# Two kernel-similarity layers through DRAM: row scales ahead of the sums on POOL, kernel copies where attention needs them, SP's reads and loads in another order

## The chip, the cores and the metric

The kernel runs on one core of one Trainium2 chip. The metric is the device time of one execution in microseconds (us). The engines are named as in the profile: PE multiplies matrices, DVE, ACT and POOL work on tiles element by element, and SP only issues DMA transfers.

## The reference

`x` has 32 batches of 256 x 512 numbers, `adj` is a 256 x 256 matrix. Four layers follow each other, each as `x = layernorm(x + layer(x))`. Layers 0 and 1 (attention, and a hop over `adj`) aren't touched by the change. Layers 2 and 3 are alike and differ in their weights:

```python
z_l = einsum('bnd,ed->bne', h, W_lang); z_g = einsum('bnd,ed->bne', h, W_grav); v = einsum('bnd,ed->bne', h, W_V)
zn  = z_l / maximum(norm(z_l), EPS)
A_l = maximum(einsum('bnd,bmd->bnm', zn, zn), 0) * not_eye
A_g = exp(-maximum(sq + sq.T - 2 * einsum('bnd,bmd->bnm', z_g, z_g), 0) / (2 * sigma * sigma)) * not_eye
K   = w_l * row_stochastic(A_l * adj) + (1 - w_l) * row_stochastic(A_g * adj)
out = einsum('bnd,ed->bne', einsum('bnm,bmd->bnd', K, v), W_O)
```

## The kernel before

Layers 2 and 3 work on pairs of batches: 16 pairs in each layer, 32 turns in all, one pair (`b` = 0 and 1) in each turn. The first 519 us are layers 0 and 1. Every engine has its own program, written out by hand; the engines wait for each other at semaphores, and an engine that waits does nothing that stands later in its program. Products run on float32r numbers, split into a high and a low part (`HI`, `LO`), three passes for a product.

In a turn PE does, in this order: 32 matmuls of the half Gram matrices (L1557, into `wide`), 24 of attention for the pair before (`k0` to `k3`, L1478 with `l_kT`, the kernel matrices K turned over), 48 of the values (`v0` to `v3`, L1478 with `l_wvo`), and 72 of the projections for the next pair (`l0 l2 l1 l3 g0 g2 g1 g3`, L1520 and L1524). Attention, values and projections go through four PSUM banks (`l_ring`), in turn: a product can start when the one four places ahead of it has left its bank. ACT takes the high part out (`high`, L1093), DVE the low part (`low`, L1209), and only DVE's instruction sets the bank free. So `l1` waits for the low part of `v2`, `g0` for that of `l0`, `g3` for that of `l3`.

Around this runs the making of K. DVE takes the diagonals out of the Gram halves; ACT copies the halves to `half`; DVE turns them in blocks of 32 (`half_transposed`, L1343) into `turned`; SP writes `turned` to DRAM and reads it back as `halfT`; POOL adds it to `half` (`whole_gram`, L1050). The norms go through DRAM too (`norm_rows`) and come back as `rows`. DVE then makes the two kernels from them (`scaled_adjacency` L1362, `cosines`, `gaussians`, `normalisers`, `combine`) and turns K (`kernel_transposed`, L1355), again into `turned`, which for `b` = 1 must wait until that of `b` = 0 is in DRAM. SP brings K through DRAM into `kT` (L985, L988), ACT makes its high part (`kernel_high`, L1129), POOL its low part (`kernel_low`, L1056), and attention can begin.

When attention of the pair before is done, DVE adds the residual `s` (`residual`, L1282) and takes the moments; POOL makes the row scales from them (`row_scales`, L1043 and L1045); ACT normalises (`normalise`, L1135); SP stores `s` and, when the store has landed, loads the next pair's rows into the same tile (L1004). Last, SP loads the blocks of `x` for the pair after the next (`load_blocks`, L93, four DMAs into `l_x_tr`), which DVE turns at the start of a turn.

One turn in 32, between the layers, also makes the next layer's weight products: its wait for `wv` and `woT` (`load_vo`) stands ahead of four products `o0` to `o3` (L1599).

Of the kernel before, what the change touches and what calls it, by code (L numbers as in the profile page):

```python
# [7 lines left out]
ALU = mybir.AluOpType  # L8
# [3 lines left out]
P = 128  # L12
# [788 lines left out]
def kernel_similarity_layers(nc, setup, operands, out):  # L801
# [10 lines left out]
    with ExitStack() as ctx:  # L812
# [79 lines left out]
        halfT_loaded = sem("halfT_loaded")  # L892
# [3 lines left out]
        rows_loaded = sem("rows_loaded")  # L896
        k_out = sem("k_out")
        kT_loaded = sem("kT_loaded")
# [62 lines left out]
        def _(sp):  # L961
# [68 lines left out]
        def _(pool):  # L1030
# [16 lines left out]
            def whole_gram(u, b):  # L1047
                pool.wait_ge(halfT_loaded, 16 * (B * u + b + 1))
# [15 lines left out]
            def turn(u, par, names, layer, ahead):  # L1064
# [19 lines left out]
            pairs(pool, turn)  # L1084
            for b in range(B):
                row_scales(LAYERS * PAIRS - 1, b)

        @block.scalar
        def _(act):
# [37 lines left out]
            def kernel_high(u, b):  # L1127
                act.wait_ge(kT_loaded, 16 * (B * u + b + 1))
# [9 lines left out]
            def turn(u, par, names, layer, ahead):  # L1138
# [32 lines left out]
                halves_out(1, 0)  # L1171
                halves_out(1, 1)
# [19 lines left out]
            pairs(act, turn)  # L1192
            for b in range(B):
# [3 lines left out]
        def _(dve):  # L1197
# [104 lines left out]
            def turn(u, par, names, layer, ahead):  # L1302
# [367 lines left out]
```

## Time and profile before

| | us |
|---|---|
| median of 3 runs | 2150.54 (2150.06 to 2153.7) |
| the profiled execution's own time | 2153.91 |
| its span | 2152.1 |
| PE busy | 1891.8 (88%) |
| DVE busy | 1545.1 (72%) |
| ACT busy | 903.2 (42%) |
| POOL busy | 861.5 (40%) |
| DMA queue, share of 16 engines | 46.9% |

The span runs from the first to the last instruction; the execution's own time is 1.8 us more. A busy share is a mean over layers that differ: PE is busy in 489 of the first 519 us, and in 610 of the 692 us from turn 1 to turn 14.

### The profile page before, as it was taken

Reading aid. Unit: us, or ns where it says so; the run is one execution under the profiler, and the core shown is the slowest. Engines: PE = TensorE matmul, PEld = TensorE weight load, DVE = VectorE, ACT = ScalarE, POOL = GpSimd, SP = SyncE. Lnnn points to the kernel's source line nnn. Section 1 sums busy time; section 2 is a strip of 40 time slices with the busy share of each in tenths; the row PEclk is TensorE's granted clock in tenths of the full one; section 3 lists DMA queues with packets and bytes.
Section 4 is the critical chain, followed back from the end, with each engine's and each line's share of the span. In section 5 each row is a group of like instructions: output and inputs, shape, how many; then the busy total and the mean of one; then the engine's idle time right before and its main releaser. Section 6 shows DMA issues by size and latency. Waiting matters only on the chain.

```text
span 2152.1 us, 32085 instructions
## 1 busy us (share of the span) xinstructions
PE 1891.8 (88%) x9048; PEld 1545.5 (72%) x9048; DVE 1545.1 (72%) x4440; ACT 903.2 (42%) x1914; POOL 861.5 (40%) x749
## 2 busy tenths in 40 slices
PE   6999999999888888888988887988888888888885
PEld 6999999977676666677776764767766777666664
DVE  6888888865676776677776663667766767777775
ACT  4777777753333333333333331333333333333332
POOL 5888888842232223233233320233332333322232
PEclk9999999999999999999999998999999999999997
DMA  2233333353555555454554543454454555455534
GB/s 90 98 108 116 117 117 117 123 165 91 120 138 133 141 135 132 127 122 125 130 142 125 151 123 98 111 133 122 122 131 124 143 122 153 128 142 136 134 110 122
DMA packets 440763, 270.00 MB, mean 125 GB/s; under 512 B 288363, under 2 KB 362859, under 8 KB 440716
## 3 DMA queue, kind: packets, MB, share of 16 engines
q1 hardware_dynamic: 440716, 269.43, 46.9%
q8 instruction: 22, 0.36, 0.1%
q14 instruction: 25, 0.20, 0.0%
HBM read 168.63 MB, written 100.73 MB: 125 GB/s over the span
## 4 chain that ended last, share of the span: by engine, by line
issue 22%; DMA 17%; SPq 15%; POOL 10%; PE 6%; ACT 5%; DVE 3%; POOLq 0%; ACTq 0%; DVEq 0%
SPq L93 10%; DMA out_x<-l_s 6%; POOL l_xT L1061 5%; DMA l_kT<-kernel_blocks 4%; SPq L985 3%; DMA half_blocks<-l_turned 3%; DMA kernel_blocks<-l_turned 3%; PE wide L1557 2%; ACT l_s L1135 2%; POOL l_kT L1056 2%; PE l_ring L1520 1%; PE l_ring L1503 1%; DMA norm_rows<-l_rn 1%; DMA l_halfT<-half_blocks 1%; PE l_ring L1524 1%
## 5 line engine op out<-in xcount | busy, mean ns | idle before, releaser
L1056 POOL TENSOR_TENSOR l_kT<-l_kT 128x512 fp32r<-128x512 f32 x64 | 81.8, 1279 | 708.5 <-ACT l_kT L1129 708.5
L1478 PE MATMUL l_ring<-l_wvo,l_xT 128*128 128x512 f32 x1536 | 353.4, 389 | 0.0
L1478 PEld LDWEIGHTS l_ring<-l_wvo,l_xT 128*128 128x128 f32 x1536 | 288.3, 188 | 59.9
L1520 PE MATMUL l_ring<-l_xT,l_wg 128*128 128x512 f32 x640 | 198.7, 445 | 134.8 <-DVE l_uT L1209 133.8
L1050 POOL TENSOR_TENSOR l_half<-l_half,l_halfT 128x1024 f32<-128x1024 f32 x64 | 156.3, 2443 | 393.1 <-DMA l_halfT<-half_blocks 393.1
L1209 DVE TENSOR_TENSOR l_uT<-l_ring,l_uT 128x512 fp32r<-128x512 f32 x256 | 167.2, 682 | 179.9 <-ACT l_uT L1093 176.5
L1520 PEld LDWEIGHTS l_ring<-l_xT,l_wg 128*128 128x128 f32 x640 | 125.4, 207 | 192.2 <-DVE l_uT L1209 168.7
L1557 PE MATMUL wide<-l_uT,l_xT 128*128 128x512 f32 x1024 | 252.5, 406 | 0.0
L1135 ACT ACTIVATE l_s<-l_s,l_nmr,l_rstd 128x512 f32<-128x512 f32 x128 | 97.0, 806 | 350.2 <-POOL l_nmr L1045 350.2
L1557 PEld LDWEIGHTS wide<-l_uT,l_xT 128*128 128x128 f32 x1024 | 205.9, 201 | 47.0
L1209 DVE TENSOR_TENSOR l_v<-l_ring,l_v 128x512 fp32r<-128x512 f32 x128 | 88.2, 689 | 191.8 <-ACT l_v L1093 188.4
L1520 PE MATMUL l_ring<-l_xT,l_wl 128*128 128x512 f32 x640 | 178.4, 410 | 51.5 <-DVE l_v L1209 51.2
L1093 ACT ACTIVATE l_uT<-l_ring 128x512 fp32r<-128x512 f32 x256 | 138.2, 594 | 157.8 <-PE l_ring L1524 157.8
L1478 PE MATMUL l_ring<-l_v,l_kT 128*128 128x512 f32 x768 | 181.5, 392 | 18.4 <-issue 17.8
L673 PE MATMUL wide<-a_y,a_e 128*128 128x258 f32 x1536 | 193.7, 285 | 0.4 <-POOL a_e L323 0.4
L673 PEld LDWEIGHTS wide<-a_y,a_e 128*128 128x128 f32 x1536 | 189.3, 191 | 0.7 <-POOL a_e L323 0.7
L1520 PEld LDWEIGHTS l_ring<-l_xT,l_wl 128*128 128x128 f32 x640 | 118.2, 192 | 95.8 <-DVE l_v L1209 72.9
L1129 ACT ACTIVATE l_kT<-l_kT 128x512 fp32r<-128x512 f32 x64 | 40.1, 626 | 343.0 <-DMA l_kT<-kernel_blocks 343.0
L1478 PEld LDWEIGHTS l_ring<-l_v,l_kT 128*128 128x128 f32 x768 | 145.3, 189 | 49.6 <-issue 18.2
L1061 POOL TENSOR_TENSOR l_xT<-l_x_tr,l_xT 128x512 fp32r<-128x512 f32 x128 | 163.2, 1297 | 43.2 <-ACT l_xT L1114 43.2
L323 POOL TENSOR_TENSOR a_e<-a_e,a_e 128x512 fp32r<-128x512 f32 x128 | 161.5, 1298 | 13.0 <-ACT a_e L384 13.0
L1524 PE MATMUL l_ring<-l_xT,l_wg 128*128 128x512 f32 x512 | 158.7, 438 | 0.0
(146 smaller groups left out, 3475.2 us busy)
## 6 DMA issues: line engine op xcount, KB each, us to landing
l_x_tr<-out_x SPq DMA_DIRECT2D x128, 256.0 KB, 5.0
half_blocks<-l_turned SPq DMA_DIRECT2D x256, 128.0 KB, 2.9
l_halfT<-half_blocks SPq DMA_DIRECT2D x64, 512.0 KB, 4.3
l_s<-out_x SPq DMA_DIRECT2D x32, 1024.0 KB, 5.3
out_x<-l_s SPq DMA_DIRECT2D x64, 512.0 KB, 4.3
a_x_in<-in_x SPq DMA_DIRECT2D x32, 512.0 KB, 3.2
a_x_res<-in_x SPq DMA_DIRECT2D x32, 512.0 KB, 4.1
out_x<-a_yout SPq DMA_DIRECT2D x32, 512.0 KB, 2.8
```

Source lines behind the costliest of these rows:

```text
L93: sp.dma_start(self.x_tr[rows].rearrange("p t (i a) -> p t i a", a=BLOCK), pair_blocks(self.out, pair, self.BATCHES, quarter)).then_inc(se ...
L323: nc.gpsimd.tensor_tensor(e2[par][:, LO, c], e[:, c], e2[par][:, HI, c].bitcast(F32), ALU.subtract).then_inc(e_lo, 1)
L673: ins = nc.tensor.matmul(agg[:, i, 0:YW], e2[par][:, l, c, i * P:(i + 1) * P], y2[par][:, r, c, 0:YW], start=(c == 0 and (l, r) == PASSES[0]),
L1050: nc.gpsimd.tensor_tensor(whole, whole, halfT[:, b].rearrange("p q x t -> p x q t"), ALU.add).then_inc(gram_whole, 1)
L1061: nc.gpsimd.tensor_tensor(xT2[par][:, LO, t], x_tr[:, t], xT2[par][:, HI, t].bitcast(F32), ALU.subtract).then_inc(xT_ready, 1)
L1093: nc.scalar.activation(target(name, par)[HI], ring[:, order.bank(name)], ACT.Copy).then_inc(hi_ready, 1)
L1135: nc.scalar.activation(s[:, i], s[:, i], ACT.Identity, bias=nmr[:, i:i + 1], scale=rstd[:, i:i + 1]).then_inc(y_ready, 1)
L1209: nc.vector.tensor_tensor(lo, ring[:, order.bank(name)], hi.bitcast(F32), ALU.subtract).then_inc(ring_free, 1)
L1478: ins = nc.tensor.matmul(ring[:, bank], lhs(l, k), rhs(r, k), start=(n == 0), stop=(n == 3 * len(ks) - 1))
L1520: nc.tensor.matmul(ring[:, bank], w[:, h, k, of], xT[:, HI, k], start=(k == COLUMNS[j][0] and h == HI), stop=False)
L1524: ins = nc.tensor.matmul(ring[:, bank], whole, xT[:, LO, k], start=False, stop=(k == ND - 1))
L1557: ins = nc.tensor.matmul(gram[:, i], xT2[par][:, HI, k, i * P:(i + 1) * P], uT2[:, r, k, :, b * C:(b + 1) * C], start=(k == LATEST[0] and ...
```

## The change

Six things change, all in layers 2 and 3:

1. SP: the four steps of `swap_half` are separate functions and are issued in another order. The blocks of `b` = 1 go out ahead of the read of `rows` for `b` = 0; `norms_out` and `norms_back` of `b` = 1 stand behind `half_back`; `load_blocks` stands ahead of `norms_back(u, 1)`, the stores and the load of `s`.
2. SP: `load_vo` stands between the two `swap_kernel`.
3. POOL: `row_scales(u - 1, 0)` stands ahead of `whole_gram(u, 0)`; `whole_gram` is two instructions of half the size, and those who wait for it wait for both; `kernel_low` of `b` = 1 moves into the next turn, behind `norms(u, 0)`.
4. ACT: `kernel_high(u, 0)` stands behind all copies out of the ring; `kernel_high` of `b` = 1 moves into the next turn, ahead of the last `halves_out`.
5. DVE: `half_transposed(1)` stands between the two residuals of `b` = 0.
6. `halfT_loaded`, `rows_loaded` and `kT_loaded` are one semaphore for each `b`, so that the counts fit the new order.

```diff
-                for b in range(B):
-                    swap_half(u, b)
+                half_blocks_out(u, 0)
+                norms_out(u, 0)
+                half_back(u, 0)
+                half_blocks_out(u, 1)
+                norms_back(u, 0)
+                half_back(u, 1)
+                norms_out(u, 1)
+                if following is not None:
+                    sp.wait_ge(xT_ready, ND * u + 2 * ND)
+                    operands.load_blocks(sp, following)
+                norms_back(u, 1)
                 if previous is not None:
                     for b in range(B):
                         store(u - 1, previous, b)
                     sp.wait_ge(y_stored, START + 16 * B * u)
                 sp.dma_start(s[:], pair_rows(pair)).then_inc(xres_loaded, 16)
-                if following is not None:
-                    sp.wait_ge(xT_ready, ND * u + 2 * ND)
-                    operands.load_blocks(sp, following)
-                for b in range(B):
-                    swap_kernel(u, b)
+                swap_kernel(u, 0)
                 if "b3" in names:
                     sp.wait_ge(ring_free, order.filled("b3"))
                     operands.load_vo(sp, layer + 1)
+                swap_kernel(u, 1)
...
             def whole_gram(u, b):
-                nc.gpsimd.tensor_tensor(whole, whole, halfT[:, b].rearrange("p q x t -> p x q t"),
-                                        ALU.add).then_inc(gram_whole, 1)
+                other, each = halfT[:, b].rearrange("p q x t -> p x q t"), NC * 2 * NC // 2
+                for part in range(2):
+                    of = slice(each * part, each * (part + 1))
+                    nc.gpsimd.tensor_tensor(whole[:, of], whole[:, of], other[:, of], ALU.add).then_inc(gram_whole, 1)
...
                 norms(u, 0)
+                if before:
+                    kernel_low(u - 1, 1)
...
                 norms(u, 1)
+                if before:
+                    row_scales(u - 1, 0)
                 whole_gram(u, 0)
                 if before:
-                    row_scales(u - 1, 0)
                     row_scales(u - 1, 1)
                 whole_gram(u, 1)
                 kernel_low(u, 0)
-                kernel_low(u, 1)
...
                 halves_out(1, 0)
+                if before:
+                    kernel_high(u - 1, 1)
                 halves_out(1, 1)
...
-                highs("l0", "l2", "l1")
+                highs("l0", "l2", "l1", "l3", "o0", "o1", "o2", "o3", "g0", "g2", "g1", "g3")
                 kernel_high(u, 0)
-                highs("l3", "o0", "o1", "o2", "o3", "g0", "g2", "g1", "g3")
-                kernel_high(u, 1)
...
                     residual(u - 1, 0, order)
+                half_transposed(1)
+                if before:
                     residual(u - 1, 1, order)
-                half_transposed(1)
-                if before:
                     row_moments(u - 1, 0)
```

What stands on SP's queue in the last but one turn of a layer, before the change, from the read of `rows` for `b` = 0 to the last read of K (`L971` writes the half blocks, `L974` the norms, `L977` reads `halfT`, `L979` reads `rows`, `L992` stores, `L93` loads the blocks of `x`, `L985` and `L988` bring K through DRAM):

```order
L979 DMA l_rows<-norm_rows 128x256
L971 DMA half_blocks<-l_turned 32x4x256 x4
L974 DMA norm_rows<-l_rn 128x2
L977 DMA l_halfT<-half_blocks 128x1024
L979 DMA l_rows<-norm_rows 128x256
L992 DMA out_x<-l_s 128x2x512 x2
L1004 DMA l_s<-out_x 128x4x512
L93 DMA l_x_tr<-out_x 32x64x32 x4
L985 DMA kernel_blocks<-l_turned 32x4x128 x4
L988 DMA l_kT<-kernel_blocks 128x512
L985 DMA kernel_blocks<-l_turned 32x4x128 x4
L988 DMA l_kT<-kernel_blocks 128x512
```

The same stretch after it (`L976` the norms, `L981` `halfT`, the `L985` of `norm_rows` now the read of `rows`, `L998` the stores, `L1020` the load of `s`, `L991` and `L994` the kernel):

```order
L971 DMA half_blocks<-l_turned 32x4x256 x4
L985 DMA l_rows<-norm_rows 128x256
L981 DMA l_halfT<-half_blocks 128x1024
L976 DMA norm_rows<-l_rn 128x2
L93 DMA l_x_tr<-out_x 32x64x32 x4
L985 DMA l_rows<-norm_rows 128x256
L998 DMA out_x<-l_s 128x2x512 x2
L1020 DMA l_s<-out_x 128x4x512
L991 DMA kernel_blocks<-l_turned 32x4x128 x4
L994 DMA l_kT<-kernel_blocks 128x512
L991 DMA kernel_blocks<-l_turned 32x4x128 x4
L994 DMA l_kT<-kernel_blocks 128x512
```

The half blocks of `b` = 1 have moved up past the read of `rows`, and `l_x_tr` stands ahead of the stores and of `l_s`, no longer right ahead of the kernel blocks.

On ACT, the second half of turn 1 and its end, before (`l_uT` are the projections, `l_kT` the kernel's high part, `l_s` the normalised rows):

```order
L1135 ACTIVATE l_s<-l_s,l_nmr,l_rstd 128x512 x2
L1093 ACTIVATE l_v<-l_ring 128x512
L1161 ACTIVATE l_t_g<-l_half,l_inv_s 128x256 x2
L1135 ACTIVATE l_s<-l_s,l_nmr,l_rstd 128x512 x2
L1093 ACTIVATE l_v<-l_ring 128x512 x2
L1161 ACTIVATE l_t_g<-l_half,l_inv_s 128x256 x2
L1093 ACTIVATE l_v<-l_ring 128x512
L1093 ACTIVATE l_uT<-l_ring 128x512 x3
L1129 ACTIVATE l_kT<-l_kT 128x512
L1093 ACTIVATE l_uT<-l_ring 128x512 x5
L1129 ACTIVATE l_kT<-l_kT 128x512
```

And after, in the same turn, from the kernel copy of the pair before on:

```order
L1146 ACTIVATE l_kT<-l_kT 128x512
L1170 ACTIVATE l_half<-wide 128x256
L1171 ACTIVATE l_half<-wide,l_nsq 128x256
L1152 ACTIVATE l_s<-l_s,l_nmr,l_rstd 128x512 x2
L1110 ACTIVATE l_v<-l_ring 128x512
L1178 ACTIVATE l_t_g<-l_half,l_inv_s 128x256 x2
L1152 ACTIVATE l_s<-l_s,l_nmr,l_rstd 128x512 x2
L1110 ACTIVATE l_v<-l_ring 128x512 x2
L1178 ACTIVATE l_t_g<-l_half,l_inv_s 128x256 x2
L1110 ACTIVATE l_v<-l_ring 128x512
L1110 ACTIVATE l_uT<-l_ring 128x512 x8
L1146 ACTIVATE l_kT<-l_kT 128x512
```

The first copy of `l_kT` no longer stands between the third and the fourth projection, and the one of `b` = 1 comes in the middle of the next turn's Gram halves.

On POOL, turn 1 before (`l_xT_0` the low part of x, `l_rn` the norms, `l_half` the sums with what was read back, `l_rstd` and `l_nmr` the row scales, `l_kT` the kernel's low part):

```order
L1061 TENSOR_TENSOR l_xT_0<-l_x_tr,l_xT_0 128x512 x2
L1038 TENSOR_TENSOR l_rn<-l_sqm,l_expo 128x2
L1061 TENSOR_TENSOR l_xT_0<-l_x_tr,l_xT_0 128x512 x2
L1038 TENSOR_TENSOR l_rn<-l_sqm,l_expo 128x2
L1050 TENSOR_TENSOR l_half<-l_half,l_halfT 128x1024
L1043 TENSOR_TENSOR l_rstd<-l_ve,l_expo 128x2
L1045 TENSOR_TENSOR l_nmr<-l_nmean,l_rstd 128x2
L1043 TENSOR_TENSOR l_rstd<-l_ve,l_expo 128x2
L1045 TENSOR_TENSOR l_nmr<-l_nmean,l_rstd 128x2
L1050 TENSOR_TENSOR l_half<-l_half,l_halfT 128x1024
L1056 TENSOR_TENSOR l_kT<-l_kT 128x512 x2
```

And after:

```order
L1075 TENSOR_TENSOR l_xT_0<-l_x_tr,l_xT_0 128x512 x2
L1050 TENSOR_TENSOR l_rn<-l_sqm,l_expo 128x2
L1070 TENSOR_TENSOR l_kT<-l_kT 128x512
L1075 TENSOR_TENSOR l_xT_0<-l_x_tr,l_xT_0 128x512 x2
L1050 TENSOR_TENSOR l_rn<-l_sqm,l_expo 128x2
L1055 TENSOR_TENSOR l_rstd<-l_ve,l_expo 128x2
L1057 TENSOR_TENSOR l_nmr<-l_nmean,l_rstd 128x2
L1065 TENSOR_TENSOR l_half<-l_half,l_halfT 128x512 x2
L1055 TENSOR_TENSOR l_rstd<-l_ve,l_expo 128x2
L1057 TENSOR_TENSOR l_nmr<-l_nmean,l_rstd 128x2
L1065 TENSOR_TENSOR l_half<-l_half,l_halfT 128x512 x2
L1070 TENSOR_TENSOR l_kT<-l_kT 128x512
```

The first pair `l_rstd`, `l_nmr` has moved ahead of the first sum, each sum is two instructions of 512 columns, and one of the two `l_kT` comes a turn later, ahead of half of the `l_xT_0`.

## Rows read from the trace of the kernel before

**Rows 1.** windows of three stretches, PE's L1557 alone (count, granted clock)
```profile
566.60:1259.05 692.45, 112.88 (x448) 92.18 (x448) 0.94 0.53 133
1259.05:1353.90 94.85, 7.46 (x32) 6.03 (x32) 0.89 0.34 92
1353.90:2047.90 694.00, 109.89 (x448) 89.66 (x449) 0.95 0.52 132
```

**Rows 2.** timeline of PE, turn 11 (start, us, what, idle before)
```profile
1061.50 7.45 PE L1557 MATMUL wide<-l_uT,l_xT 128*128 128x512 f32 x32
1074.23 11.04 PE L1478 MATMUL l_ring<-l_wvo,l_xT 128*128 128x512 f32 x48
1085.11 1.52 PE L1520 MATMUL l_ring<-l_xT,l_wl 128*128 128x512 f32 x6
1090.86 1.67 PE L1520 MATMUL l_ring<-l_xT,l_wl 128*128 128x512 f32 x6 [1.51 <-DVE l_v L1209]
1096.11 1.66 PE L1520 MATMUL l_ring<-l_xT,l_wg 128*128 128x512 f32 x6 [0.69 <-DVE l_uT L1209]
1106.43 2.08 PE L1520 MATMUL l_ring<-l_xT,l_wg 128*128 128x512 f32 x4 [3.35 <-DVE l_uT L1209]
```

**Rows 3.** windows in turn 11, all engines (granted clock behind POOL)
```profile
1072.00:1103.00 31.00, 28.77 (x123) 22.37 (x121) 24.78 (x69) 8.14 (x15) 6.57 (x6) 1.00 0.70 170
1106.00:1112.00 6.00, 5.57 (x13) 4.43 (x14) 3.29 (x6) 2.22 (x5) 1.07 (x2) 0.50 0.18 44
```

**Rows 4.** timeline of ACT in turn 11
```profile
1081.22 1.52 ACT L1135 ACTIVATE l_s<-l_s,l_nmr,l_rstd 128x512 f32<-128x512 f32 x2 [10.88 <-POOL l_nmr L1045]
1104.53 0.63 ACT L1129 ACTIVATE l_kT<-l_kT 128x512 fp32r<-128x512 f32 x1 [10.43 <-DMA l_kT<-kernel_blocks]
1105.07 2.04 ACT L1093 ACTIVATE l_uT<-l_ring 128x512 fp32r<-128x512 f32 x4
```

**Rows 5.** timeline of POOL, then of DVE, in turn 11
```profile
1077.86 2.40 POOL L1050 TENSOR_TENSOR l_half<-l_half,l_halfT 128x1024 f32<-128x1024 f32 x1 [6.81 <-DMA l_halfT<-half_blocks]
1086.75 2.48 POOL L1050 TENSOR_TENSOR l_half<-l_half,l_halfT 128x1024 f32<-128x1024 f32 x1 [4.65 <-DMA l_halfT<-half_blocks]
...
1086.56 2.96 DVE L1362 TENSOR_TENSOR l_t_l<-l_rows,l_adj_off 128x256 f32<-128x256 f32 x2
1095.98 0.74 DVE L1362 TENSOR_TENSOR l_t_l<-l_rows,l_adj_off 128x256 f32<-128x256 f32 x2
1102.18 0.77 DVE L1355 STREAM_TRANSPOSE l_turned<-l_t_l 128x256 f32<-128x256 f32 x2 [0.40 <-DMA kernel_blocks<-l_turned]
```

**Rows 6.** timeline of SP's DMA issues, turn 11 (start, us)
```profile
1072.83 0.34 SPq L977 DMA_DIRECT2D l_halfT<-half_blocks  x1
1076.10 2.33 SPq L971 DMA_DIRECT2D half_blocks<-l_turned  x4
1082.75 0.34 SPq L977 DMA_DIRECT2D l_halfT<-half_blocks  x1
1090.40 7.45 SPq L93 DMA_DIRECT2D l_x_tr<-out_x  x4
1097.97 2.81 SPq L985 DMA_DIRECT2D kernel_blocks<-l_turned  x4
1102.10 0.34 SPq L988 DMA_DIRECT2D l_kT<-kernel_blocks  x1
```

**Rows 7.** the page: low copies (busy, mean ns); DMA issue, us to landing
```profile
L1209 DVE TENSOR_TENSOR l_uT<-l_ring,l_uT 128x512 fp32r<-128x512 f32 x256 | 167.2, 682 | 179.9 <-ACT l_uT L1093 176.5
...
l_x_tr<-out_x SPq DMA_DIRECT2D x128, 256.0 KB, 5.0
```

**Rows 8.** timelines of DVE, SP and PE, turn 15
```profile
1306.83 0.41 DVE L1220 TENSOR_TENSOR l_wg<-l_ring,l_wg 128x256 fp32r<-128x256 f32 x1
...
1321.40 0.51 SPq L88 DMA_DIRECT2D l_stage_b<-in_woT  x1
...
1329.65 16.25 PE L1599 MATMUL l_ring<-l_stage_b,l_stage_a 128*128 128x512 f32 x32 [14.95 <-DMA l_stage_b<-in_woT]
```

More of the change, by code:

```diff
@@ L891, in kernel_similarity_layers @@
         half_out = sem("half_out")
-        halfT_loaded = sem("halfT_loaded")
+        halfT_loaded = [sem(f"halfT_loaded{b}") for b in range(B)]
         half_turned = sem("half_turned")
@@ L895, in kernel_similarity_layers @@
         rn_out = sem("rn_out")
-        rows_loaded = sem("rows_loaded")
+        rows_loaded = [sem(f"rows_loaded{b}") for b in range(B)]
         k_out = sem("k_out")
-        kT_loaded = sem("kT_loaded")
+        kT_loaded = [sem(f"kT_loaded{b}") for b in range(B)]
         k_turned = sem("k_turned")
@@ L965, in _, with half_blocks_out @@
             operands.load_z(sp, 1)
-            def swap_half(u, b):
+            def half_blocks_out(u, b):
                 sp.wait_ge(half_turned, BC * (B * u + b + 1))
@@ L972, in swap_half, with norms_out @@
                                  turned[of].rearrange("s (r x) -> s r x", r=P // BLOCK)).then_inc(half_out, 16)
+            def norms_out(u, b):
                 sp.wait_ge(rn_ready, B * u + b + 1)
@@ L975, in swap_half, with half_back, norms_back @@
                              rn[:, NC * b:NC * (b + 1)]).then_inc(rn_out, 16)
+            def half_back(u, b):
                 sp.wait_ge(half_out, BLOCK_LOADS * (B * u + b + 1))
-                sp.dma_start(halfT[:, b].rearrange("p q x t -> p (q x t)"), half_dram[b]).then_inc(halfT_loaded, 16)
+                sp.dma_start(halfT[:, b].rearrange("p q x t -> p (q x t)"), half_dram[b]).then_inc(halfT_loaded[b], 16)
+            def norms_back(u, b):
                 sp.wait_ge(rn_out, 16 * (B * u + b + 1))
-                sp.dma_start(rows[:, b], rn_dram[b].partition_broadcast(P)).then_inc(rows_loaded, 16)
+                sp.dma_start(rows[:, b], rn_dram[b].partition_broadcast(P)).then_inc(rows_loaded[b], 16)
             def swap_kernel(u, b):
@@ L987, in swap_kernel @@
                 sp.wait_ge(k_out, BLOCK_LOADS * (B * u + b + 1))
-                sp.dma_start(kT[:, b].rearrange("p q x t -> p (q x t)"), k_dram[b]).then_inc(kT_loaded, 16)
+                sp.dma_start(kT[:, b].rearrange("p q x t -> p (q x t)"), k_dram[b]).then_inc(kT_loaded[b], 16)
             def store(before, pair, b):
@@ L1084, in _ @@
             pairs(pool, turn)
+            kernel_low(LAYERS * PAIRS - 1, 1)
             for b in range(B):
@@ L1127, in kernel_high @@
             def kernel_high(u, b):
-                act.wait_ge(kT_loaded, 16 * (B * u + b + 1))
+                act.wait_ge(kT_loaded[b], 16 * (u + 1))
                 nc.scalar.activation(kT2[:, HI, b].rearrange("p m (c q t) -> p (m c) q t", q=P // BLOCK, t=BLOCK),
@@ L1157, in exps @@
                 def exps(b):
-                    act.wait_ge(gram_whole, B * u + b + 1)
+                    act.wait_ge(gram_whole, 2 * (B * u + b + 1))
                     for i in range(NC * b, NC * (b + 1)):
@@ L1192, in _ @@
             pairs(act, turn)
+            kernel_high(LAYERS * PAIRS - 1, 1)
             for b in range(B):
@@ L1358, in scaled_adjacency @@
                 def scaled_adjacency(b):
-                    dve.wait_ge(rows_loaded, 16 * (B * u + b + 1))
+                    dve.wait_ge(rows_loaded[b], 16 * (u + 1))
                     for c in range(NC):
@@ L1367, in cosines @@
                 def cosines(b):
-                    dve.wait_ge(gram_whole, B * u + b + 1)
+                    dve.wait_ge(gram_whole, 2 * (B * u + b + 1))
                     for i in range(NC * b, NC * (b + 1)):
@@ L1426, in turn @@
                     residual(u - 1, 0, order)
-                    residual(u - 1, 1, order)
                 half_transposed(1)
                 if before:
+                    residual(u - 1, 1, order)
                     row_moments(u - 1, 0)
```

2 lines of the change are left out of this document (1 added, 1 removed).

## The prediction

> **What bounds the kernel now.** Layers 2 and 3 are a row of like turns, so I read the time of a turn first. The windows over the two stretches of ordinary turns hold 448 matmuls of L1557 each, 14 turns at 32, in 692.45 and 694.00 us [rows 1]: 1386.45 / 28 = 49.5 us a turn. Next comes PE's timeline of turn 11, which starts at 1061.50 (I call that T). Its 48 matmuls of the values run from 1074.23 to 1085.11, 0.2267 us each [rows 2], and a turn has 32 + 24 + 48 + 72 = 176 of them: 39.9 us. Nothing of the change alters these. So 9.6 us of a turn are PE standing or running slowly. The timeline names the places: 1.51 us ahead of `l1`, 0.69 ahead of `g0`, 3.35 ahead of `g3` [rows 2]. The granted clock is 1.00 from 1072 to 1103, through the first two, and 0.50 (1.2 GHz) in the 6 us behind the third [rows 3], which costs 3.0 us. Together 8.55, and turn 11 took about 48.5.
>
> Who makes PE wait is read on the others. ACT stands 10.43 us for K of `b` = 0 to come through DRAM, copies it at 1104.53, and only then takes four projections out, from 1105.07 on [rows 4]; the first of them is `l3`, whose bank `g3` needs. The wait ahead of `l1` is that for `v2`: ACT had stood 10.88 us for the row scales [rows 4], which POOL makes behind its sum of 1077.86 to 1080.26 [rows 5], and then for the second sum. Behind both stands SP's queue: `halfT` of `b` = 1 issued at 1082.75, K of `b` = 0 read at 1102.10 [rows 6]. DVE isn't the bound as a whole, but its program from 1086.56 to 1102.95 is one unbroken chain [rows 5].
>
> **ACT's order.** With the copy of K behind all projections, `l3` leaves its bank when PE has made it. What is late next is DVE: the low part of `l3` stands behind the turning of K for `b` = 1, which waited 0.40 for the kernel blocks and ended at 1102.18 + 0.77 = T + 41.4 [rows 5]. A low copy is 0.68 us [rows 7]. This edit alone would bring `g3` from T + 44.9 to T + 42.1. The copy and the low part of K cost nothing where they go: attention of `b` = 0 starts at T + 7.3 (32 matmuls), and that of `b` = 1 2.7 us later.
>
> **SP's order.** The blocks of `b` = 0 had landed when `halfT` was issued at 1072.83 = T + 11.3 [rows 6]. DVE now turns the halves of `b` = 1 right then; two turns of 0.77 [rows 5] for the double width, so to T + 12.9. Issue 2.33 [rows 6], to T + 15.2. From issue to landing the row gives 1082.75 - 1078.43 = 4.3 us for these blocks, with the read of `rows` ahead of them in the queue, and 1102.10 - 1100.78 = 1.3 us for the half-sized kernel blocks [rows 6]; these are the bounds. I take 3.8, near the upper one, since `halfT` of `b` = 0 is still in flight: T + 19.0 against T + 21.25 before. From there to the read of K the queue holds the same issues and waits as before, 1102.10 - 1082.75 = 19.35 us, and `norm_rows`, under 0.5: T + 38.9 (36.4 to 39.4). Before it was T + 40.6. That the blocks of `x` (7.45 us of issuing [rows 6]) now go out first only turns the sequence round: the store comes later, and SP still waits for it to land before the load of `s`.
>
> **POOL's and DVE's order.** POOL's first sum ends at T + 18.8 and ACT's row scales came 0.96 later [rows 4, 5]. Now those of `b` = 0 come ahead of it, so `v0` is copied out without a wait. Those of `b` = 1 still come behind: with 0.4 for the second instruction T + 20.2, two rows normalised 1.5 [rows 4], a high copy 0.5 (2.04 / 4 [rows 4]) and a low one 0.7 [rows 7]: `v1` is free at T + 23.0, and before it was just ahead of 1086.56 = T + 25.1. From there DVE's chain to the end of turned K is 1102.95 - 1086.56 = 16.4 us, less 0.4 of waiting and 2.2 that the next paragraph prices, 13.8. `v2` lies early in it, before `l1` is due at T + 27.7, so the 1.51 us go.
>
> The 2.2 us are a row: two multiplications of L1362 took 2.96 us while POOL's sum ran (1086.75 to 1089.23), and 0.74 when POOL was idle [rows 5]. With the sum in two halves DVE may get in between them, which leaves 1.1 us of it; if not, all 2.2 stay. I take the middle, 1.7. DVE would be through at T + 23.0 + 13.8 + 1.7 = T + 38.5.
>
> The Trainium skill (SBUF — State Buffer, on who interferes with whom) says that DVE with two SBUF inputs and GpSimd share a port pair, and that whichever starts first holds it for the whole instruction. By that rule the half-sized sum would hold DVE for at most half as long, 1.1 us, and DVE would be through at T + 37.9 in place of T + 38.5.
>
> **The sum.** DVE's last turning of K needs the kernel blocks of `b` = 0 out of `turned`, at T + 38.9: it ends at T + 39.7, `l3` is free at T + 40.4. PE, with 0.5 us lost at `g0` and `g1` (0.69 before [rows 2]), would reach `g3` (8 matmuls ahead of the end) at 39.9 - 1.8 + 0.5 = T + 38.6. It waits 1.8 and ends the turn at T + 42.2. I price the clock at nothing, since waits of 1.51 and 0.69 left it at 1.00 [rows 2, 3]; if 1.8 us is enough to lose it, 3.0 us a turn are added. So 49.5 - 42.2 = 7.3 us in 28 turns: 205 us.
>
> Turn 15, between the layers, is priced by itself. PE stood 14.95 us for the weights, from 1314.7; they were issued at 1321.40, 8.25 ahead of PE's start. Bank `b3` was free at 1307.24 [rows 8]. Now they are issued then: 1307.3 + 0.5 + 8.25 = 1316.1, a wait of 1.4, so 13.5 saved, and with half of an ordinary turn's gain 17 us. Turn 0, turn 30 and the last turn with its tail have parts of the same waits; I put 4 us to each, 12 us.
>
> 205 + 17 + 12 = 234. The profiled execution took 2153.9, 3.4 more than the median of the runs: 1920 against its own time, **1917 us** for the runs.
>
> **The rivals.** *PE never waits*: the half blocks land after 1.3 us and DVE gets in between POOL's halves. A turn is then 40.4, 255 us in 28 turns, and 1864 us in the end. Against it stands that DVE's chain alone reaches T + 37.9.
>
> *The rows of the norms come late*: `rows` of `b` = 1 is now issued behind the blocks of `x`, at about T + 27.5. Each of those takes 5.0 us to land [rows 7]. DVE needs `rows` at about T + 32. If it must queue behind them and they are slowed by `halfT`, it lands at T + 34, everything behind it is 2 us later, a turn is 44.2, and the time 28 x 5.3 + 17 + 8 = 173 less: 1977 us. The Trainium skill (DMA: Bandwidth & Descriptors, HWDGE ordering) says that descriptors are consumed in ring order on each engine, which speaks for such a queue.
>
> *The SP queue stays late*: nothing is gained in landing, or the kernel blocks wait behind the 1 MB of `s` right ahead of them, and `g3` waits 3.5 us with the halved clock behind it. A turn is 39.9 + 0.5 + 3.5 + 3.0 = 46.9; 73 + 17 + 8 = 98 less, 2052 us.
>
> *The next turn pays, and more*: ACT stands for K of `b` = 1 with `halves_out` and all of the values behind it, and POOL with two `x_low`. By the sum K of `b` = 1 is turned at T + 39.7 and lands some 6 us later (1104.53 - 1097.97 = 6.6 for the other [rows 4, 6]), T' + 4 of the next turn, while ACT comes to it at about T' + 7. Each us past T' + 7 is a us of the turn; past T' + 14 the kernel is slower than before. At T' + 15 it gives 2180 us. For it speaks only that SP has all of it in one queue.
>
> *It does nothing*: SP's queue was the period in itself, and the waits only change their names: 2150. Against it: the queue from the first `halfT` to the first K is 29.3 of the turn's 48.5 us (1072.83 to 1102.10 [rows 6]).
>
> **Chances.** The forecast (turns of 41 to 43.5 us) 0.53; rows late 0.15; SP late 0.15; PE never waits 0.08; slower 0.06; nothing 0.03. Out of 1862 to 2045 lie the last two cases and half of SP late and of PE never waiting, 0.2 in all. A measurement of this kernel tells 0.2% (4 us) from no change. Faster 0.92, same 0.02, slower 0.06.
>
> **What would show it.** Turns (starts of L1557) of 42 us; no wait ahead of `l1`; one below 2 us ahead of `g3`, for a low part of L1209 behind the turned K and no longer behind ACT's copy of K; a granted clock of 1.00 within the layers; `halfT` of `b` = 1 issued at T + 19 and K of `b` = 0 at T + 39; `o0` waiting 1 to 2 us. I'm wrong if the wait ahead of `g3` stays over 3 us with the clock at 0.50 behind it, if L1362 of `b` = 1 waits for `rows`, or if attention waits for `l_kT`.

## Result and the profile after

The changed kernel takes 2034.0 us (median of 4 runs, 2029.7 to 2037.2) against 2150.3 of the kernel before: a ratio of 0.947, with an interval of 0.942 to 0.952. It is faster, but the gain is 116 us where 234 were forecast. The time lies inside the range, closer to the rival in which SP's queue stays late (2052 us) than to the forecast (1917 us).

The windows over the two stretches of ordinary turns, L1575 alone (the line of the half Gram matrices now; columns as in [rows 1]):

```profile
566.60:1213.90 647.30, 110.19 (x448) 89.91 (x448) 0.97 0.56 142
1213.90:1287.60 73.70, 7.54 (x32) 6.12 (x32) 1.00 0.44 122
1287.60:1934.50 646.90, 108.47 (x448) 88.09 (x448) 0.97 0.56 142
```

28 turns in 1294.2 us are 46.2 us a turn, against 49.5 in [rows 1]: 3.3 us less, 92 us in all, where 7.3 us a turn were forecast. Turn 15 takes 73.7 us in place of 94.85 and gives 21 more. PE's timeline of turn 10, its first and its last products:

```profile
983.78 8.24 PE L1575 MATMUL wide<-l_uT,l_xT 128*128 128x512 f32 x32
997.30 11.04 PE L1496 MATMUL l_ring<-l_wvo,l_xT 128*128 128x512 f32 x48
1008.18 1.52 PE L1538 MATMUL l_ring<-l_xT,l_wl 128*128 128x512 f32 x6
...
1020.61 1.67 PE L1538 MATMUL l_ring<-l_xT,l_wg 128*128 128x512 f32 x6
1026.30 1.96 PE L1538 MATMUL l_ring<-l_xT,l_wg 128*128 128x512 f32 x4 [3.09 <-DVE l_uT L1227]
1029.76 0.46 PE L1575 MATMUL wide<-l_uT,l_xT 128*128 128x512 f32 x1
```

T is 983.78. The wait of 1.51 us ahead of `l1` [rows 2] is gone, and so is that ahead of `g0`. The one ahead of `g3` is 3.09 us (the median over the 28 turns is 3.1, and was 3.6 before), hardly less than the 3.35 of before, and the granted clock behind it is again below full:

```profile
983.78:1023.20 39.42, 39.39 (x169) 31.87 (x167) 30.31 (x96) 17.31 (x33) 15.80 (x16) 0.98 0.59 145
...
1026.30:1029.70 3.40, 3.40 (x8) 2.72 (x9) 1.74 (x3) 0.00 (x0) 0.00 (x0) 0.52 0.43 122
...
1026.30:1032.00 5.70, 5.70 (x18) 4.58 (x19) 3.11 (x6) 1.14 (x3) 0.81 (x1) 0.70 0.44 119
```

5.7 us at 0.70 cost 1.7 us (5.70 x 0.30). What DVE waited for is another thing than before:

```profile
1006.72 0.69 DVE L1227 TENSOR_TENSOR l_v<-l_ring,l_v 128x512 fp32r<-128x512 f32 x1 [3.56 <-ACT l_v L1110]
1007.33 1.85 DVE L1380 TENSOR_TENSOR l_t_l<-l_rows,l_adj_off 128x256 f32<-128x256 f32 x2
...
1016.05 0.76 DVE L1380 TENSOR_TENSOR l_t_l<-l_rows,l_adj_off 128x256 f32<-128x256 f32 x2 [0.33 <-DMA l_rows<-norm_rows]
...
1024.90 0.77 DVE L1373 STREAM_TRANSPOSE l_turned<-l_t_l 128x256 f32<-128x256 f32 x2 [3.03 <-DMA kernel_blocks<-l_turned]
```

ACT has taken `l3` out long before. DVE has K of `b` = 1 ready at 1021.87 (1024.90 - 3.03), but can't turn it: the kernel blocks of `b` = 0 are still being read from `turned`. SP's DMA issues show since when:

```profile
997.17 1.77 SPq L971 DMA_DIRECT2D half_blocks<-l_turned  x4
999.05 0.38 SPq L985 DMA_DIRECT2D l_rows<-norm_rows  x1
1002.67 0.34 SPq L981 DMA_DIRECT2D l_halfT<-half_blocks  x1
1003.06 0.42 SPq L976 DMA_DIRECT2D norm_rows<-l_rn  x1
1003.77 7.86 SPq L93 DMA_DIRECT2D l_x_tr<-out_x  x4
1011.74 1.56 SPq L985 DMA_DIRECT2D l_rows<-norm_rows  x1
1013.60 1.05 SPq L998 DMA_DIRECT2D out_x<-l_s  x2
1018.79 0.39 SPq L1020 DMA_DIRECT2D l_s<-out_x  x1
1019.30 1.93 SPq L991 DMA_DIRECT2D kernel_blocks<-l_turned  x4
1024.82 0.34 SPq L994 DMA_DIRECT2D l_kT<-kernel_blocks  x1
```

`halfT` of `b` = 1 is issued at 1002.67 = T + 18.9. K of `b` = 0 is read at 1024.82 = T + 41.0, the same 41 as before (T + 40.6 [rows 6]). From the last issue of the kernel blocks (1019.30 + 1.93 = 1021.23) it takes 3.6 us to the read, and it took 1.3 in [rows 6]. What stands differently is what is ahead in the queue: the load of `s`, 1 MB, issued at 1018.79.

Turn 10 is one of the milder turns. By the medians over the 28 turns it takes 23.2 us from `halfT` of `b` = 1 to the read of K, where it took 19.1 before, and DVE waits 1.4 us for `rows` of `b` = 1, where turn 10 shows 0.33.

### The profile page after: what moved, and what is told of

Same layout as the page of the kernel before. It is cut to its first block, busy times and chain, and to the rows that moved or that the text cites. A ratio compares the mean times of both kernels' runs of the same rounds, so it can differ in the third digit from the quotient of the medians.

```text
span 2034.0 us, 32149 instructions
## 1 busy us (share of the span) xinstructions
PE 1852.1 (91%) x9048; PEld 1529.1 (75%) x9048; DVE 1505.8 (74%) x4440; ACT 925.7 (46%) x1914; POOL 873.0 (43%) x813
## 4 chain that ended last, share of the span: by engine, by line
DMA 22%; SPq 22%; PE 19%; DVE 7%; issue 5%; ACT 1%; DVEq 0%; POOL 0%; ACTq 0%; POOLq 0%
SPq L93 12%; DMA half_blocks<-l_turned 9%; PE wide L1575 8%; DMA out_x<-l_s 6%; DMA kernel_blocks<-l_turned 6%; SPq L971 3%; DVE l_turned L1361 3%; PE l_ring L1538 3%; PE l_ring L1542 3%; SPq L985 2%; SPq L991 2%; PE l_ring L1496 2%; PE l_ring L1521 1%; DVE l_uT L1227 1%; SPq L998 1%
## 5 line engine op out<-in xcount | busy, mean ns | idle before, releaser
L1110 ACT ACTIVATE l_uT<-l_ring 128x512 fp32r<-128x512 f32 x256 | 152.1, 597 | 489.0 <-PE l_ring L1542 489.0
L1538 PE MATMUL l_ring<-l_xT,l_wg 128*128 128x512 f32 x640 | 189.8, 429 | 119.8 <-DVE l_uT L1227 119.2
L1538 PEld LDWEIGHTS l_ring<-l_xT,l_wg 128*128 128x128 f32 x640 | 118.8, 198 | 180.0 <-DVE l_uT L1227 158.7
L1575 PE MATMUL wide<-l_uT,l_xT 128*128 128x512 f32 x1024 | 248.5, 402 | 0.0
L1575 PEld LDWEIGHTS wide<-l_uT,l_xT 128*128 128x128 f32 x1024 | 202.2, 197 | 44.8
L1065 POOL TENSOR_TENSOR l_half<-l_half,l_halfT 128x512 f32<-128x512 f32 x128 | 167.1, 1327 | 90.8 <-DMA l_halfT<-half_blocks 90.8
L1538 PE MATMUL l_ring<-l_xT,l_wl 128*128 128x512 f32 x640 | 167.2, 391 | 1.8 <-DVE l_v L1227 1.8
L1542 PE MATMUL l_ring<-l_xT,l_wg 128*128 128x512 f32 x512 | 152.0, 423 | 0.0
L1542 PE MATMUL l_ring<-l_xT,l_wl 128*128 128x512 f32 x512 | 136.9, 389 | 0.0
```

The source lines that it names most:

```text
L1065: nc.gpsimd.tensor_tensor(whole[:, of], whole[:, of], other[:, of], ALU.add).then_inc(gram_whole, 1)
L1110: nc.scalar.activation(target(name, par)[HI], ring[:, order.bank(name)], ACT.Copy).then_inc(hi_ready, 1)
L1538: nc.tensor.matmul(ring[:, bank], w[:, h, k, of], xT[:, HI, k], start=(k == COLUMNS[j][0] and h == HI), stop=False)
L1542: ins = nc.tensor.matmul(ring[:, bank], whole, xT[:, LO, k], start=False, stop=(k == ND - 1))
L1575: ins = nc.tensor.matmul(gram[:, i], xT2[par][:, HI, k, i * P:(i + 1) * P], uT2[:, r, k, :, b * C:(b + 1) * C], start=(k == LATEST[0] and ...
```

## Experiments

The theory with which I went to the chip: the kernel blocks queue behind `s`. Before, the 7.5 us of issuing the blocks of x stood between the two, and `s` landed unseen. Rivals: the wait for the stores to land makes them late; DVE's own chain is what `g3` waits for; POOL's and DVE's order carries the gain. The runs were made in four sets, each on one chip with the kernel before beside it, which took 2150, 2201, 2172 and 2172 us; so only ratios to it are compared. The turns compare only roughly: those of the changed kernel are 46.2 us in one set and 47.3 in another. "To read" is the time from the last issue of the kernel blocks of `b` = 0 to the read of K, "read" when that is in the turn, both as medians over the turns of the trace; "turn" is the mean of turns 1 to 14.

| kernel | ratio (interval) | turn, us | to read, us | read |
|---|---|---|---|---|
| before | 1 | 49.5 | 1.3 | T + 41.5 |
| changed | 0.947 (0.942 to 0.952) | 46.2 | 3.6 | T + 41.6 |
| changed_again | 0.947 (0.943 to 0.951) | 47.3 | 3.7 | T + 42.5 |
| s_behind_k0 | 0.893 (0.890 to 0.897) | 43.8 | 1.3 | T + 39.9 |
| stores_behind_k0 | 0.895 (0.891 to 0.899) | 43.7 | 1.7 | T + 35.2 |
| old_sp | 0.939 (0.936 to 0.943) | 46.6 | 1.3 | T + 42.6 |
| x_between | 0.965 (0.961 to 0.969) | 48.6 | 1.3 | T + 43.5 |
| old_act | 0.997 (0.995 to 0.999) | 51.6 | 3.6 | T + 43.4 |
| rows_early | 0.921 (0.916 to 0.926) | 45.2 | 3.6 | T + 40.5 |
| rows_early_s_behind | 0.878 (0.875 to 0.881) | 41.4 | 1.3 | T + 37.2 |
| best_one_sum | 0.877 (0.874 to 0.881) | 41.5 | 1.3 | T + 37.5 |
| best_old_scales | 0.902 (0.898 to 0.906) | 43.4 | 1.3 | T + 37.3 |
| old_scales | 0.951 (0.947 to 0.956) | 47.1 | 3.6 | T + 42.8 |
| weights_late | 0.954 (0.951 to 0.958) | 46.7 | 3.7 | T + 42.7 |

**The load of s behind K.**

```diff
-            def swap_kernel(u, b):
+            def swap_kernel(u, b, stored=False):
                 sp.wait_ge(k_turned, BC * u + NC * (b + 1))
+                if stored:
+                    sp.wait_ge(y_stored, START + 16 * B * u)
...
-                    sp.wait_ge(y_stored, START + 16 * B * u)
+                swap_kernel(u, 0, previous is not None)
                 sp.dma_start(s[:], pair_rows(pair)).then_inc(xres_loaded, 16)
-                swap_kernel(u, 0)
```

The wait for the stores has moved into `swap_kernel`, and so stays ahead of the kernel blocks.

> The changed kernel, with the load of s issued behind the write and the read of K of b = 0 instead of ahead of them. SP still waits for the stores to land before it writes the kernel blocks, so these are issued when they are now. Theory (the kernel blocks queue behind the 1 MB of s): from the last issue of the kernel blocks to the read of K it takes 1.3 to 2 us instead of 3.6, DVE's wait ahead of L1373 of b = 1 falls from 3.0 to about 1, PE's wait ahead of g3 from 3.1 to about 1 us and with it the halved clock goes: turns of 43 us in place of 46.2, about 1945 us. Rival (the wait for the stores to land is what makes them late, the queue costs nothing): turns stay within 0.5 us of 46.2, about 2034 us.

It took 0.893. SP's issues of turn 10 of this kernel:

```profile
980.07 9.27 SPq L93 DMA_DIRECT2D l_x_tr<-out_x  x4
989.46 1.53 SPq L985 DMA_DIRECT2D l_rows<-norm_rows  x1
991.29 1.05 SPq L1000 DMA_DIRECT2D out_x<-l_s  x2
996.57 1.80 SPq L993 DMA_DIRECT2D kernel_blocks<-l_turned  x4
999.69 0.34 SPq L996 DMA_DIRECT2D l_kT<-kernel_blocks  x1
1000.22 0.40 SPq L1022 DMA_DIRECT2D l_s<-out_x  x1
1000.74 2.02 SPq L993 DMA_DIRECT2D kernel_blocks<-l_turned  x4
1006.40 0.34 SPq L996 DMA_DIRECT2D l_kT<-kernel_blocks  x1
```

The stores, the wait for them and the kernel blocks follow as before, but from the last issue (996.57 + 1.80) to the read it is 1.3 us now. The K of `b` = 1, which stands behind `s` in this kernel, has inherited the longer way (1000.74 + 2.02 to 1006.40: 3.6 us) and nobody waits for it. The theory holds: the ratio falls by 5.4 points, 1.2 more than the expectation gave (1945 of 2150 is 0.905), though the turns of 43.8 us are a little longer than the 43 expected. DVE's wait for the kernel blocks isn't 1 us but gone in nearly every turn, and so is PE's wait ahead of `g3`. What PE still waits for is DVE, and DVE for the rows of the norms:

```profile
950.88 0.76 DVE L1381 TENSOR_TENSOR l_t_l<-l_rows,l_adj_off 128x256 f32<-128x256 f32 x2 [3.27 <-DMA l_rows<-norm_rows]
...
993.94 0.76 DVE L1381 TENSOR_TENSOR l_t_l<-l_rows,l_adj_off 128x256 f32<-128x256 f32 x2 [1.77 <-DMA l_rows<-norm_rows]
```

Over the 28 turns this wait has a median of 2.5 us.

**The stores behind K too.**

```diff
+                swap_kernel(u, 0)
                 if previous is not None:
                     for b in range(B):
                         store(u - 1, previous, b)
                     sp.wait_ge(y_stored, START + 16 * B * u)
                 sp.dma_start(s[:], pair_rows(pair)).then_inc(xres_loaded, 16)
-                swap_kernel(u, 0)
```

> The changed kernel, with the stores, the wait for them and the load of s all behind the write and the read of K of b = 0. Theory: the kernel blocks go out as soon as they are turned, at T + 32 to 33, no wait of DVE on them is left, PE waits less than 1 us ahead of g3, turns of 41 us, about 1890 us. If both the queue behind s and the wait for the stores count, this is 1 to 2 us a turn below the run with the load of s alone moved. Rival (DVE's own chain of K of b = 1 is what g3 waits for): turns of 43 us or more, over 1945 us.

K is read 4.7 us earlier still, and the ratio doesn't move (0.895). So the 1890 us expected here were wrong: once the queue behind `s` is gone, K of `b` = 0 is in time, and the rows are next.

**SP's order of before**, with all other edits kept (the diff is the SP part of the change, reversed, but for `load_vo`).

> The changed kernel with SP's order of before (load_blocks behind the load of s, the rows of b = 0 ahead of the half blocks of b = 1), the load of the weights left in its new place. Theory: the kernel blocks land at about T + 40.6, as before, no later than they do now (T + 41), so SP's new order gives nothing and this stays at 2034, between 2020 and 2055 us. Rival (the new order is worth the 2.2 us a turn that the prediction gave it): 62 us more, about 2095 us.

0.939, in another set than the changed kernel's 0.947, and the two intervals just touch. By the ratio it is a little below the range expected (2020 of 2150 is 0.940). SP's new order has given nothing, and perhaps has taken 0.8%. It reads `halfT` earlier and lets the kernel blocks leave `turned` when they did before.

**The blocks of x between s and K.**

```diff
-                if following is not None:
-                    sp.wait_ge(xT_ready, ND * u + 2 * ND)
-                    operands.load_blocks(sp, following)
                 norms_back(u, 1)
...
                 sp.dma_start(s[:], pair_rows(pair)).then_inc(xres_loaded, 16)
+                if following is not None:
+                    sp.wait_ge(xT_ready, ND * u + 2 * ND)
+                    operands.load_blocks(sp, following)
                 swap_kernel(u, 0)
```

> The changed kernel with load_blocks back between the load of s and K of b = 0, all else of the new order kept. Theory (it was the 7.5 to 9 us of issuing the blocks of x, between s and the kernel blocks, that let s land unseen before; the new place of load_blocks took that cover off): from the last issue of the kernel blocks to the read of K 1.3 to 1.5 us again; DVE's wait for kernel_blocks falls from 3.0 to 1 us or less; a ratio of 0.91 to 0.93. Rival (the queue is as long wherever the blocks of x stand): 0.947.

One of the three forecasts came. The way to the read is 1.3 us again, so the cover is what I took it for. But DVE's wait for the kernel blocks, expected to fall to 1 us or less, grew to 6.2 (median), and the ratio is 0.965 where 0.91 to 0.93 were expected: the kernel is slower than the changed one. A wait of DVE's and the issues of SP ahead of it say why:

```profile
922.18 0.34 SPq L981 DMA_DIRECT2D l_halfT<-half_blocks  x1
922.57 0.42 SPq L976 DMA_DIRECT2D norm_rows<-l_rn  x1
927.11 0.32 SPq L985 DMA_DIRECT2D l_rows<-norm_rows  x1
927.73 1.05 SPq L998 DMA_DIRECT2D out_x<-l_s  x2
934.18 0.40 SPq L1016 DMA_DIRECT2D l_s<-out_x  x1
934.86 7.66 SPq L93 DMA_DIRECT2D l_x_tr<-out_x  x4
942.63 3.35 SPq L991 DMA_DIRECT2D kernel_blocks<-l_turned  x4
947.31 0.34 SPq L994 DMA_DIRECT2D l_kT<-kernel_blocks  x1
...
947.39 0.77 DVE L1373 STREAM_TRANSPOSE l_turned<-l_t_l 128x256 f32<-128x256 f32 x2 [6.49 <-DMA kernel_blocks<-l_turned]
```

Between the write of the norms at 922.57 and their read at 927.11 SP stands 4 us with nothing to issue. In the changed kernel `load_blocks` fills just this time. The blocks of x can cover one of the two waits, and the change moved them from the one to the other. Behind `s` they also keep the kernel blocks back: these are first issued at T + 39.4 (median), and at T + 36.3 in the changed kernel.

**ACT's copy of K between l1 and l3 again.**

```diff
-                highs("l0", "l2", "l1", "l3", "o0", "o1", "o2", "o3", "g0", "g2", "g1", "g3")
+                highs("l0", "l2", "l1")
                 kernel_high(u, 0)
+                highs("l3", "o0", "o1", "o2", "o3", "g0", "g2", "g1", "g3")
```

> The changed kernel with ACT's copy of K of b = 0 back between l1 and l3. Theory: l3 leaves its bank only when K of b = 0 has come through DRAM, some 3 us later than now; the wait ahead of g3 is 5 to 6 us and turns are 49 us: about 2110 us, so that this one move carries most of the gain. Rival (the gain comes from POOL's and DVE's order): under 2060 us.

0.997: with this undone, all else of the change together is worth 0.3%. PE's wait ahead of `g3` in turn 11 of it is 6.44 us, since ACT stands for K with `l3` behind it:

```profile
1129.97 2.07 PE L1539 MATMUL l_ring<-l_xT,l_wg 128*128 128x512 f32 x4 [6.44 <-DVE l_uT L1228]
...
1112.08 0.60 ACT L1110 ACTIVATE l_uT<-l_ring 128x512 fp32r<-128x512 f32 x1 [1.67 <-PE l_ring L1543]
1128.07 0.63 ACT L1146 ACTIVATE l_kT<-l_kT 128x512 fp32r<-128x512 f32 x1 [15.39 <-DMA l_kT<-kernel_blocks]
```

The size was underrated: I had expected 3 to 4 points, it is 5. And the 0.3% are a balance. Turn 15 of this run still takes 74.2 us in place of some 95, which is 0.9% of the time; so its ordinary turns must be longer than those of the kernel before, by some 0.5 us each (an estimate from 0.9% less 0.3% of 2201 us in 28 turns; the kernel before has no trace on this chip). That it is SP's new order which costs this, as `old_sp` suggests, wasn't shown. Nor was ACT's edit run alone on the kernel before.

**The rows of the norms early**, alone and with `s` behind K.

```diff
                 norms_back(u, 0)
+                norms_out(u, 1)
                 half_back(u, 1)
-                norms_out(u, 1)
+                norms_back(u, 1)
...
                     operands.load_blocks(sp, following)
-                norms_back(u, 1)
```

> The changed kernel with the norms of b = 1 written ahead of half_back and read back ahead of load_blocks, and the load of s where it is, ahead of K of b = 0. Theory (the kernel blocks behind s set the wait ahead of g3; rows only matter once these are gone): DVE's wait for rows goes, that for kernel_blocks grows by as much or nearly, and the ratio is 0.93 to 0.95. Rival (rows are the bound): 0.90 or less, as much as both edits together gave less the 0.893 of the other.

> The load of s behind K of b = 0, and in addition the norms of b = 1 written ahead of half_back and read back (rows) ahead of load_blocks. Theory (with the kernel blocks no longer behind s, DVE's wait of 1 to 2.5 us for rows of b = 1 is next): that wait goes, PE's waits ahead of g1 and g3 fall from 1.7 to below 0.7 us a turn, and the ratio to the kernel before is 0.87 to 0.88 in place of 0.893. Rival (SP now stands 3 to 4 us for the norms to land ahead of load_blocks, and everything behind it is later by that): the ratio is 0.90 or more.

Together 0.878, as expected, and no run is faster (`best_one_sum` is level with it): 1907 us where the kernel before takes 2172. Alone it is 0.921: more than the theory gave (0.93 to 0.95), and less than the rival (0.90 or less). DVE's wait for `rows` is gone, but that for the kernel blocks hasn't grown by as much, as the theory said: it fell from 3.0 to 2.4 us (medians). The edit does a second thing: K of `b` = 0 is read 1.1 us earlier in the turn, as SP holds less. With the norms' read ahead of them, the blocks of x take SP 6.2 us to issue where they take 8.7 in the changed kernel, and the read itself 0.3 where it takes 1.4 (medians). Which of the two effects carries how much was not taken apart. The two timelines of both edits together, first of PE in turn 11 of `rows_early_s_behind`, from start to start 40.8 us:

```profile
977.07 7.42 PE L1576 MATMUL wide<-l_uT,l_xT 128*128 128x512 f32 x32
...
1017.91 1.29 PE L1576 MATMUL wide<-l_uT,l_xT 128*128 128x512 f32 x5
```

PE has no wait of 0.2 us or more in it, and the granted clock over turns 1 to 14 is 1.00:

```profile
562.80:1142.90 580.10, 103.84 (x448) 84.04 (x448) 1.00 0.69 157
```

SP in the same turn:

```profile
992.23 0.43 SPq L976 DMA_DIRECT2D norm_rows<-l_rn  x1
995.24 0.32 SPq L981 DMA_DIRECT2D l_halfT<-half_blocks  x1
998.57 0.32 SPq L985 DMA_DIRECT2D l_rows<-norm_rows  x1
999.19 6.26 SPq L93 DMA_DIRECT2D l_x_tr<-out_x  x4
1005.72 1.92 SPq L1000 DMA_DIRECT2D out_x<-l_s  x2
```

**POOL's order**, on the changed kernel and on the fastest.

```diff
-                if before:
-                    row_scales(u - 1, 0)
                 whole_gram(u, 0)
                 if before:
+                    row_scales(u - 1, 0)
                     row_scales(u - 1, 1)
```

> The changed kernel with the row scales of b = 0 behind the sum of b = 0 on POOL again. Theory (v0 and v1 are then taken out later, PE waits ahead of l1 and g0, but the wait ahead of g3 is set by the kernel blocks and swallows it): less than 1 us a turn more, within 25 us of the changed kernel. Rival (the scales carry part of the gain): 1.5 us a turn or 40 us and more.

> The fastest so far (load of s behind K of b = 0, rows ahead of load_blocks) with POOL's row scales of b = 0 behind the sum again. Theory (with the wait ahead of g3 gone, v0 and v1 taken out late show as a wait ahead of l1 or g0): 1 to 2 us a turn more, a ratio of 0.89 to 0.905 in place of 0.878. Rival (worth nothing here either): under 0.883.

Nothing that can be told on the changed kernel (0.951 against 0.947, the intervals overlap), 2.4 points on the fastest, where PE then waits ahead of `l1` and `g0`:

```profile
980.78 1.66 PE L1538 MATMUL l_ring<-l_xT,l_wl 128*128 128x512 f32 x6 [1.68 <-DVE l_v L1227]
...
986.03 1.65 PE L1538 MATMUL l_ring<-l_xT,l_wg 128*128 128x512 f32 x6 [0.69 <-DVE l_uT L1227]
```

A wait that is swallowed by a later one is worth nothing until that one is gone.

**The sum as one instruction**, on the fastest.

```diff
-                for part in range(2):
-                    of = slice(each * part, each * (part + 1))
-                    nc.gpsimd.tensor_tensor(whole[:, of], whole[:, of], other[:, of], ALU.add).then_inc(gram_whole, 1)
+                nc.gpsimd.tensor_tensor(whole, whole, other, ALU.add).then_inc(gram_whole, 2)
```

> The fastest so far with each of POOL's sums as one instruction of 1024 columns again. Theory (DVE is held by the sum for 2.2 us instead of 1.1): DVE's L1380 of b = 0 takes 2.5 to 3 us instead of 1.8, and PE waits 0.5 to 1 us a turn more: a ratio of 0.883 to 0.895. Rival (there is slack for it): within 0.003 of 0.878.

0.877: the split is worth nothing here, and I had expected up to 1.5 points. In this kernel POOL's second sum no longer falls on L1380's place, so that there is nothing for DVE to be held by. What the split does while they do meet was not measured by itself.

**The weights late, and the changed kernel again.**

```diff
-                if "b3" in names:
-                    sp.wait_ge(ring_free, order.filled("b3"))
-                    operands.load_vo(sp, layer + 1)
                 swap_kernel(u, 1)
+                if "b3" in names:
+                    sp.wait_ge(ring_free, order.filled("b3"))
+                    operands.load_vo(sp, layer + 1)
```

> The changed kernel with the load of the weights behind both kernels again, as before. Theory: PE stands about 14 us ahead of o0 once, with some 5 us of halved clock behind it, and the time is 15 to 21 us above the changed kernel. Rival (the shorter turn between the layers comes from the other edits): within 6 us of it.

> The changed kernel as it is, to stand beside the three others on the same chip. Theory and rival alike: 0.947 of the kernel before, and the wait from the last issue of the kernel blocks of b = 0 to the read of K about 3.6 us in each turn.

2073.6 against 2058.1 us on one chip: 15.5 us, with a wait of 14.52 us ahead of `o0` in place of 3.90. As expected. So 0.7 of the 5.3 points come from this line.

## Why the prediction was right or wrong

**The bound** was read rightly: the turn is set by the wait ahead of `g3` and the clock behind it. The fastest kernel, with both gone, has turns of 41.4 us.

**ACT's order** was right, and is what the change can't do without: with it undone 0.997 is left. SP's order (0.939) and POOL's (0.951) can each be undone and the gain stays; the place of the weights is worth 0.7 points of its own. Whether ACT's edit alone gives the rest was not run.

**SP up to halfT** was right: T + 19.0 forecast, T + 18.9 measured.

**SP from there to K is the step that failed.** "From there to the read of K the queue holds the same issues and waits as before, 19.35 us", and with the norms T + 38.9. It was 1024.82 - 1002.67 = 22.15 us, T + 41.0. By the medians over the 28 turns it is 23.2 us, against 19.1 before. I took the sum of a sequence to be the same in another order. It isn't: the kernel blocks took 2.3 us longer from their last issue to the read, because what was now ahead of them was `s` and no longer 7.5 us of issuing (`s_behind_k0` and `x_between` both bring back the 1.3 us). That the blocks of x "only turn the sequence round" was the sentence that hid it. In the same stretch they took 7.86 us to issue in place of 7.45, and the read of `rows` behind them 1.56, where the one for `b` = 0 took 0.38; shorter issues of the stores and the kernel blocks made up for these. In most turns they did not: the medians are 8.7 us in place of 7.3 for the blocks of x and 1.4 in place of 0.4 for the read, against 0.7 and 0.9 us less for the stores and the kernel blocks. The rival that SP stays late named this very mechanism, "the kernel blocks wait behind the 1 MB of `s` right ahead of them", and got 0.15. Its price for a turn was 46.9 us, and 46.2 was measured.

**The clock** was priced at nothing for a wait of 1.8 us. The wait was 3.09, and 1.7 us of clock came with it. Of the 4.0 us between 42.2 and 46.2, 2.1 are K's lateness and 1.7 are this, by turn 10. What a wait of 1.8 us there would have done to the clock, no run shows by itself. This was the sign named for being wrong: a wait over 3 us ahead of `g3`, and a granted clock near 0.50 behind it (0.52 over 3.4 us).

**POOL's and DVE's order**: `v1` was free at 1006.72 + 0.69 = T + 23.6 (T + 23.0 forecast), DVE's chain would have ended at T + 38.9 (T + 38.5). L1380 of `b` = 0 took 1.85 us for its two in place of 2.96 [rows 5], so of the 2.2 us 1.1 stayed. My 1.7 was too much. The Trainium skill (SBUF — State Buffer, on who interferes with whom) has it that whoever issues first gets the shared ports for the whole instruction, and 1.1 us was the bound by that rule; this row agrees. But the gain it was to bring, in `v0` and `v1`, lay under the wait ahead of `g3`.

**Rows late**, a rival with 0.15, held in part, and its sign for being wrong (L1362 of `b` = 1, now L1380, waits for `rows`) was seen. DVE waited for them 1.4 us (median; 0.33 in turn 10), and 2.5 in the kernel with `s` behind K. DVE's lateness by it lay under the wait ahead of `g3`. But the place of the norms' read also cost SP time ahead of K, and that was not hidden: `rows_early` gained 2.6 points with `s` still ahead of K.

**The next turn pays**, a rival with 0.06, did not come: of the ordinary turns only turn 16, right behind the turn between the layers, has waits of PE of 0.3 us or more in the first 30 us; one of them is its attention waiting 1.57 us for POOL's low part of K.

**Turn 15** gave 21 us, 17 were forecast: the wait ahead of `o0` is 0.91 us (1.4 forecast), which saves 14.0 us. The same 32 matmuls behind it took 14.00 us where they had taken 16.25 [rows 8]: the clock stayed at 1.00, and these 2.2 us were not priced.

```profile
1265.62 14.00 PE L1617 MATMUL l_ring<-l_stage_b,l_stage_a 128*128 128x512 f32 x32 [0.91 <-DMA l_stage_b<-in_woT]
```

**The sum**: of the 118.1 us between the two spans (2152.1 - 2034.0), 28 turns gave 92.2 where 205 were forecast, turn 15 21.1 of 17, and the rest 4.8 of 12. So the ordinary turns are the miss: 4.0 us each, of which the step from queue position to landing made 2.1 and the clock behind the longer wait 1.7.

## What to carry to other kernels

When a step is moved on a DMA queue, don't only add up the issues: look at what each transfer now stands directly behind. Here a large load whose landing nobody needed soon cost 2.3 us to the next transfer that somebody waited for. It cost that transfer nothing behind the urgent one. With a long issue between them it cost nothing either, but the issue then took its own time. Look at more than one turn too: the one that I read showed a wait of 0.33 us whose median was 1.4. And undo each part of a large change by itself: here undoing one moved line took nearly all of the gain away, undoing one group of moved lines took none, and a third was worth 2.4 points only after lines that the change had left were mended.

## What the runs showed of the hardware

Four DMAs of 64 KB each landed 1.3 us after their last issue with the blocks of x issued ahead of them, and 3.6 us after it with a 1 MB load issued 0.5 us ahead of the first; by the medians over a trace it was 1.3 wherever `s` was not right ahead of them (1.7 in one kernel), and 3.6 to 3.7 where it was. The cover had a price: the four issues took 2.8 to 2.9 us (medians) right behind the blocks of x and 1.8 to 2.1 elsewhere. Issuing the four loads of the blocks of x held SP for 6.2 to 9.5 us a turn (medians of each kernel's turns), depending on what was ahead of them; that spread was not taken apart. And the same kernel took 2150, 2172 and 2201 us in three sets, but the ratio of the changed kernel to it was 0.947 twice.
